# Attention with each projection made in two halves, in two steps that follow each other

**Profile.** How to read it: one execution, slowest core, us unless ns; L and a number is a source line. 1 busy time by engine, 2 the same in 40 slices (tenths; PEclk the granted TensorE clock), 3 DMA queues, 4 the chain that set the end, 5 groups by cost and what they waited for, 6 DMA issues and landing times.

```text
span 2374.7 us, 43804 instructions; the slowest of 8 cores (2352.9 to 2374.7 us)
## 1 busy us (share of the span) xinstructions
PE 2092.8 (88%) x15292; PEld 1282.0 (54%) x15292; DVE 793.7 (33%) x1715; ACT 882.8 (37%) x1342; POOL 468.9 (20%) x513
## 2 busy tenths in 40 slices
PE   6899999999999989847999999999999999999800
PEld 3333434343333234445777777777777777777600
DVE  3434343534344355552222222222222222222133
ACT  0477776777677876301111111111111111111134
POOL 2111121212121100003312223122231222321031
PEclk9999999999999999858999999999999999999955
DMA  9466756576543533261187493874938849397187
GB/s 153 63 84 81 97 69 89 74 92 81 83 83 67 133 122 112 92 236 23 37 173 169 82 214 84 171 172 84 215 81 168 174 87 216 77 181 157 40 288 257
DMA packets 70624, 294.61 MB, mean 124 GB/s; under 512 B 31952, under 2 KB 32464, under 8 KB 55952
## 3 DMA queue, kind: packets, MB, share of 16 engines
q0 software_dynamic: 50832, 215.50, 51.0%
q1 hardware_dynamic: 19584, 76.30, 8.9%
HBM read 883.76 MB, written 91.75 MB: 411 GB/s over the span
## 4 chain that ended last, share of the span: by engine, by line
PE 81%; DVE 6%; issue 4%; DMA 4%; ACT 4%; DVEq 0%; ACTq 0%; SPq 0%; POOL 0%; POOLq 0%
PE sc L572 16%; PE sc L569 15%; PE pa L584 11%; PE pa L501 9%; PE pa L423 8%; PE sc L481 6%; PE pa L433 5%; PE sc L584 5%; DMA xr<-xres 3%; PE pa L468 2%; ACT pt L641 2%; PE pa L458 1%; PE pa L441 1%; PE pa L452 1%; PE pa L552 1%
## 5 line engine op out<-in xcount | busy, mean ns | idle before, releaser
L641 ACT ACTIVATE pt<-sc,bnd 128x1024 bf16<-128x1024 f32 (+1 forms) x576 | 586.1, 1065 | 197.3 <-PE sc L481 190.2
L668 ACT ACTIVATE sil<-sc 128x256 f32<-128x256 f32 (+1 forms) x506 | 177.4, 352 | 976.2 <-PE sc L572 941.2
L1013 DVE TENSOR_TENSOR hid<-sil,sc 128x256 bf16<-128x256 f32 (+1 forms) x506 | 191.3, 380 | 870.0 <-ACT sil L668 746.8
L572 PE MATMUL sc<-xt,gd 128*128 128x256 bf16 (+1 forms) x4048 | 461.6, 257 | 4.5 <-issue 4.5
L569 PE MATMUL sc<-xt,gd 128*128 128x256 bf16 (+1 forms) x4048 | 460.3, 257 | 1.9 <-issue 1.8
L569 PEld LDWEIGHTS sc<-xt,gd 128*128 128x128 bf16 x4048 | 356.9, 98 | 136.7 <-issue 5.2
L572 PEld LDWEIGHTS sc<-xt,gd 128*128 128x128 bf16 x4048 | 351.4, 98 | 38.4 <-issue 6.1
L501 PE MATMUL pa<-pt,vv 128*128 128x512 bf16 (+3 forms) x1280 | 341.2, 357 | 18.7 <-DVE pt L812 16.4
L584 PE MATMUL pa<-gd,hid 128*128 128x512 bf16 x1210 | 344.4, 380 | 0.0
L1122 POOL DMA_INDIRECT gd<-wgd,wdix x184 | 182.0, 989 | 607.6 <-PE pa L584 583.9
L481 PE MATMUL sc<-qT,kT 64*128 64x512 bf16 (+3 forms) x1280 | 222.0, 359 | 28.1 <-ACT pt L641 23.0
(11 more groups left out here) (193 smaller groups left out, 1200.6 us busy)
## 6 DMA issues: line engine op xcount, KB each, us to landing
wgdb<-wgd POOLq DMA_DIRECT2D x64, 768.0 KB, 9.3
ys<-ev SPq DMA_DIRECT2D x39, 512.0 KB
gd<-wgdb SPq DMA_DIRECT2D x11, 1536.0 KB, 16.2
xsb<-xw POOLq DMA_DIRECT2D x8, 1024.0 KB, 37.4
xot<-xo SPq DMA_DIRECT2D x16, 512.0 KB, 3.8
xres<-xh SPq DMA_DIRECT2D x16, 512.0 KB, 2.6
xr<-xres SPq DMA_DIRECT2D x16, 512.0 KB, 9.0
out<-outsb SPq DMA_DIRECT2D x16, 512.0 KB, 6.6
```

The source lines that it names most:

```text
L572: m = e.matmul(o[:, 256:256 + n], gu[hc // 2][:, w0 + D + dc * 128:w0 + D + (dc + 1) * 128], x[:, dc * n:(dc + 1) * n], start=(dc == 0), s ...
L641: e.activation(pt[n % 3].rearrange("p (h q) -> p h q", h=2)[:, :, 0:w], sc[n % 2].rearrange("p (h q) -> p h q", h=2)[:, :, 0:w], AF.Exp, s ...
L668: e.activation(sil[g % NSIL][:, 0:nn], pb[g % 3][:, 0:nn], AF.Silu).then_inc(a_sil, 1)
L1013: e.tensor_mul(hid[g % NHID][:, 0:n], sil[g % NSIL][:, 0:n], pb[g % 3][:, 256:256 + n]).then_inc(v_hid, 1)
```

**Timings so far.**

- time, median of 3 runs: 2372.64 us (lowest 2368.78, highest 2617.83)
- profiled execution, its own time: 2376.34 us
- span of the profiled core: 2374.7 us
- PE busy: 2092.8 us (88%)
- ACT busy: 882.8 us (37%)
- DVE busy: 793.7 us (33%)
- POOL busy: 468.9 us (20%)
- PE busy from 230 to 320 us, in attention: 85.27 of 90 us
- ACT busy in the same stretch: 65.33 of 90 us
- granted clock in the same stretch: 0.98

**Reference program.**

```python
Q, K, V = x @ W_Q.T, x @ W_K.T, x @ W_V.T        # x: 4 x 4096 x 1024, 16 heads of 64
attn = einsum('bhqd,bhkd->bhqk', Q, K) / 8       # causal mask, softmax over keys
y = einsum('bhqk,bhkd->bhqd', softmax(attn), V)
x = layernorm(x + y @ W_O.T)
# then a mixture of experts (8 experts, top 2, hidden size 2816), again with residual and layernorm
```

**Modification.** In a step that isn't the last of its slot, a K, Q or V unit makes its first half (for K and Q the first four of eight contraction chunks, for V the first 128 tokens of 256), and the second half follows in the next step, after that step's scores and ahead of its other units and of the values. The waits stand before the first half, the signal to VectorE behind the second. A unit in the last step of a slot stays whole. No other engine's program changes.

```diff
+        def projection_half(slot, key, part):
+            kind, j, i = key
+            u = UNO[key]
+            o = unit_bank(slot, u)
+            if part == 0:
+                if u >= 2:
+                    e.wait_ge(v_u1, u - 1)
+                if slot >= 1:
+                    e.wait_ge(v_cp, slot)
+            if kind == "V":
+                g = j // 2 if j == 0 else (j + 1) // 2
+                if part == 0:
+                    e.wait_ge(l_wv[g % 2], 16 * (g // 2 + 1))
+                    e.wait_ge(l_x[i // 2], 16)
+                x0 = i // 2 * 4096 + i % 2 * 256 + part * 128
+                for dc in range(8):
+                    m = e.matmul(o[:, part * 256:(part + 1) * 256], xsb[:, x0 + dc * 512:x0 + dc * 512 + 128],
+                                 wvb[g % 2][:, dc * 256:(dc + 1) * 256], start=(dc == 0), stop=(dc == 7))
+            else:
+                hw = i if kind == "K" else 2 * i
+                c0 = D if kind == "K" else 0
+                if part == 0:
+                    e.wait_ge(l_wqk[j % 2], 16 * (j // 2 + 1))
+                    e.wait_ge(l_x[hw], 16)
+                for dc in range(4 * part, 4 * part + 4):
+                    m = e.matmul(o[:, :], wqkb[j % 2][:, c0 + dc * 128:c0 + (dc + 1) * 128],
+                                 xsb[:, hw * 4096 + dc * 512:hw * 4096 + (dc + 1) * 512], start=(dc == 0), stop=(dc == 7))
+            if part == 1:
+                m.then_inc(p_u1, 1)
...
+        begun = None
         for n in range(NQK):
             j, i = n // NST, n % NST
             s, k, _ = STEPS[i]
             if n + 1 < NQK:
                 scores(n + 1)
+            if begun is not None:
+                projection_half(4 * j + s, begun, 1)
+                begun = None
             for key in units_at(j, s, k):
-                unit(4 * j + s, key)
+                if key[0] in ("K", "Q", "V") and k + 1 < S0[s + 1] - S0[s]:
+                    projection_half(4 * j + s, key, 0)
+                    begun = key
+                else:
+                    unit(4 * j + s, key)
             if n > 0:
                 values(n - 1)
```

**Forecast.** TensorE was taken as attention's limit, about 94% busy. From 2373 us, 4 us of saved exponential waits and 9 us of new mask waits gave 2378 us, range 2362 to 2395 us.

**Outcome.** Run time went up by 0.61%.

| | before | after |
|---|---|---|
| time, median of 14 runs each | 2380.59 us | 2396.40 us |
| ratio, 95% interval | | 1.0061 (1.0040 to 1.0081) |
| first scores of pair 0 to first scores of pair 7, mean of 8 cores | 738.6 us | 753.0 us |
| last exponential of attention, from the span's start | 969.4 us | 983.9 us |
| the rest of the span | 1395.4 us | 1396.8 us |

Disturbed runs make both medians somewhat high, so the ratio is the better figure; it stands for 14.5 us (0.0061 x 2380.59). The three lower rows are worked out from the starts of instructions in the traces. Nearly the whole loss, 14.4 us, lies in the seven head pairs that carry projections.

The account below looks back on a forecast made before the run.

Parts of the forecast that it names:

- the direction: Whole kernel: 2378 us from 2373, no change that matters; within 2%: 0.95, slower by over 2%: 0.03.
- TensorE is the limit in attention: Middle of attention: TensorE busy about 94%, few listed waits, and it sets the time of each group of three steps.
- The step of 1.00 us: Attention steps without a projection: said to start 1.00 us apart, at ScalarE's pace.
- the 1.9 us: Attention steps with a K projection: its eight matmuls add 1.9 us, which the split spreads over two steps.
- the copy would push the masks behind their values: Masked steps: VectorE's 0.69 us copy delays masks, 0.3 to 0.5 us each, 42 splits, 13 to 20 us at most.
- about half of this would fall ahead of slot starts: Slot starts: ScalarE paces these anyway, so part of the 13 to 20 us of mask waits is absorbed, leaving 9 us.
- 3 to 4 us of waits for exponentials would be saved: TensorE's waits for exponentials: 6.1 us in 570 us, at most about 9 us over the stage, 3 to 4 us won.
- the split removes no matmul: TensorE in attention: the change removes no matmul, so only its waits for exponentials can be won.
- The forecast had 5 us: Whole kernel: 9 us of new mask waits less 4 us of saved exponential waits, taking 2373 to 2378 us.
- The range: Whole kernel: 2362 to 2395 us around the forecast of 2378 us.

Follow-up runs that it names:

- masks first: VectorE's copy of a split projection put behind the next step's masks, against the changed kernel: seven pairs 733.1 us where they took 753.0; ratio to before 0.9979.
- the fastest kernel: The changed kernel with VectorE's copy behind the masks and R ahead of the second half: seven pairs 721.9 us, ratio to before 0.9908.

**Why the direction was right and the size wrong.**

The measured outcome, 0.6% slower, comes first of all from VectorE's order of work in masked steps. A split projection ends a step later; VectorE waits for its second half and copies it out (0.69 us) ahead of the masks of the new step, and the values that need the masks stand still. That is 18.2 us of new waits in seven head pairs, the part of attention that carries the projections (738.6 us before, 753.0 after). With the copy put behind the masks and nothing else changed, the pairs took 733.1 us, 19.9 us less. The same edit on whole projections left the time where it was (739.6 us against 738.6).

- **That TensorE is the limit in attention: right, but for the slot starts.** There ScalarE sets the pace: 16.9 of the 23.3 us that scores waited for exponentials before stood in the first five steps of the slots. The step of 1.00 us that was read as a step without a projection is one of these; elsewhere such steps start 0.85 us apart (425.86 and 426.71, core 1 before). And a K projection adds 1.73 us from start to start (427.04 to 428.77), not the 1.9 us that its busy time shows.
- **That the copy would push the masks behind their values, for 13 to 20 us in 42 places: right in size.** It measured 18.2 us. By the kernel's order of steps there are 47 places, seven in a pair with V projections and five in the last.
- **That about half of this would fall ahead of slot starts which ScalarE paces anyway, leaving 9 us: wrong. This is the step that failed first.** The late masks cost 19.9 us net, or some 17 without the 2.5 us of projections' waits that the same edit took off whole projections too. Part of them was absorbed as forecast: 10.9 us of the new waits stand in the first five steps of the slots, and with the masks in time scores waited there for 15.4 us in place of 8.5, so 6.9 us only took the place of waits for exponentials. But a second wait took nearly the same back. The last values of a slot release VectorE's copies of its sums, and the next slot's first projection waits for these. In the same five steps projections waited for 8.7 us with late masks and for 2.8 us with the masks in time. TensorE's listed waits for these copies, from 200 to 770 us, were 6.2 us where they had been 3.0.
- **That 3 to 4 us of waits for exponentials would be saved: right for the split by itself.** With the masks in time they were 19.8 us in place of 23.3, 3.5 us less. The 9.4 us less that the changed kernel shows contain the 5.9 us that the late masks took up. What was missed is a gain: with the masks in time, the gaps between scores and projections are 3.6 us in place of 11.7. Of this, 5.3 us stood in front of V projections, 0.1 to 0.2 us each in five of the eight of a pair, where the profile names no releaser ("issue"), and went with the split; why is not shown.
- **Missed: the split removes no matmul, but it adds changes of matmul shape.** The one-matmul units onto 2 partitions (R) stand in the step of the second half, and the order scores, half, R, values has a change that scores, R, values had not: 0.096 us, 76 times, 7.3 us. With R put ahead of the half, on top of masks first, the undisturbed lengths fell by 7.2 us and the pairs by 11.2 us. No view of waits lists this cost; it is seen only in the distance between starts.

With the sizes put right the sum is, on the four cores counted, 20.4 us for the late masks, 7.3 us for the shapes, 0.1 us for the rest, and 13.7 us less of other waits (3.5 for exponentials, 8.1 of projections, 2.1 for masks): 14.1 us, as measured there; over all eight cores it was 14.4 us. The forecast had 5 us, from 9 for the masks and 4 saved. That the sum came out no further off is in part luck, as the shapes and the missed gain of projections nearly cancel.

The range ended at 2395 us, on a time before of 2372.64; with more runs the kernel before stood at 2380.59 us, so some 8 us of the gap between 2378 and 2396.40 are the base's, and 10 the change's. Counted from its own base the range went from 10.6 us faster to 22.4 us slower, and the change's 14.5 us lie inside it.

The idea of the split itself holds: with VectorE's order mended and R moved ahead of the half, the kernel is 0.9% faster than before (ratio 0.9908, 0.9865 to 0.9950).

**What to carry to other kernels.**

When work moves within a step on one engine, follow its result into the in-order queue of the engine that reads it, and ask what stands behind it there: here a copy that nobody was waiting for went ahead of a mask that TensorE needed in 0.9 us. Before writing off a wait at a stage's end as slack, ask for every later wait whether it shrinks or grows by it: here waits for exponentials shrank, and waits for copies of the sums grew by nearly the same. And count changes of matmul shape when matmuls are reordered: a small matmul is cheapest beside a change that has to be made anyway.

**What the runs showed of the hardware that was not expected.**

- **A multiply on VectorE can double beside GpSimd.** The multiply that writes y_sb took 1.53 us while GpSimd's square of 1.09 us ran (312.28 to 313.37), and 0.68 us where it had started ahead of the square, which then took 1.28 us. The kernel before has the same at its slot end (1.53 us from 309.14). Its mean on core 0 was 956 ns before, 840 ns in the changed kernel and 679 ns once the masks went first. The Trainium skill, in SBUF — State Buffer, SBUF: two separate sides, says that a VectorE instruction with two SBUF inputs and a GpSimd one that reads SBUF exclude each other for the whole instruction. The trace agrees for the multiply: 0.68 us of work plus most of the 1.09 us of the square that was under way. The square that came second took only 0.19 us more, though 0.39 us of it overlapped the multiply.
- **The clock falls to half once in most head pairs, during or shortly after TensorE's longest wait.** Each pair's third step has about 2 us of idle TensorE, while VectorE copies sums in front of the first masks (timeline of the kernel before, core 0):

```profile
410.41 1.01 PE L501 MATMUL pa<-pt,vv 128*128 128x512 bf16 x2 [2.08 <-DVE pt L812]
```

  The granted clock was 0.5 from 409.3 us on for 6.8 us, that is 1.2 GHz in place of 2.4, and the two matmuls took 1.01 us where two took 0.61; in other pairs it was 3.4 or 6.8 us, and in two of this core's none. Small edits moved this: the seven pairs had 30.6 us of it before, 43.1 us with R moved one step later, which slowed a kernel that was meant as a control, and 21.2 us in the fastest kernel. Why one edit lengthens these stretches was not settled.
